# Blocks of x brought through three small buffers, and z of each column block made between the adjacency tiles of row 0

## The diff under test

x is loaded in sixteen blocks of 512 columns, in the order in which row 0 takes its columns, into three 256 KB buffers that are idle in row 0 (`x1`, `h`, `low`). The `raw` buffers hold tiles from the start. Two z blocks are made ahead; the others are made by TensorE after the tile two places before, and rounded and split by ScalarE and VectorE after the tile of the same place. Row 0 waits for one z block per tile. The constant loads go behind tile 3 and x block 4; the preparation of the weights, the mean of w1, the rounding of the identity and one memset of `h` move later in row 0, and GpSimd's load of x for row 0 waits until half of the row is done.

```diff
@@ -49,9 +49,9 @@
     NB = N // MB
     NS = NB // SB
     HALVES = 2 * NB
-    XLOADS = RAW
-    XCOLS = N // XLOADS
     LAST = F - 1
+    XRING = 3
+    AHEAD = 2
 
 
 
@@ -192,6 +192,9 @@
         dinv = sb("dinv", [P, NB * KC])
 
         wn_t = feat[:, 0:F]
+        x_ring = [x1[:, :, :].rearrange("p c f -> p (c f)"), h[:, :, :].rearrange("p c f -> p (c f)"),
+                  low[:, :]]
         g_raw = wide[:, :].rearrange("p (c f) -> p c f", c=KC)
 
         x1_back = z_hi[:, :, :, :].bitcast(fp32)
@@ -217,6 +220,7 @@
         s_wn = sem("wn_shifted")
         s_w = sem("weights_shifted")
         s_raw = [sem(f"raw_loaded{n}") for n in range(RAW)]
+        s_x = [sem(f"x_block_loaded{n}") for n in range(XRING)]
         s_zp = sem("z_in_psum")
         s_zh = sem("z_hi_ready")
         s_z = sem("z_ready")
@@ -263,34 +267,39 @@
 
         @block.sync
         def _(sp):
-            def load_x(n):
-                sp.dma_start(raw[:, n, 0:XCOLS], x_t[:, n * XCOLS:(n + 1) * XCOLS]).then_inc(s_raw[n], 16)
+            def load_x(i):
+                if i >= XRING:
+                    sp.wait_ge(s_zp, i - XRING + 1)
+                j = column(2 * i)
+                sp.dma_start(x_ring[i % XRING], x_t[:, j * MB:(j + 1) * MB]).then_inc(s_x[i % XRING], 16)
+            def load(used, n, tile):
+                if not (isinstance(used, int) and used + n < RAW):
+                    sp.wait_ge(s_lo, 2 * used + 2 * (n - RAW) + 2)
+                sp.dma_start(raw[:, n, :], tiles[bass.ds(tile, 1), :, :].rearrange("o p n -> p (o n)")
+                             ).then_inc(s_raw[n], 16)
 
             sp.dma_start(wn_t, w0_t[F:2 * F, :]).then_inc(s_wnld, 16)
             load_x(0)
+            load_x(1)
+            for n in range(RAW):
+                load(0, n, n)
+                if n + AHEAD <= RAW:
+                    load_x(n + AHEAD)
             sp.dma_start(ws_t[:, :], w0_t[0:F, :]).then_inc(s_const, 16)
             sp.dma_start(w1_sb[:, :], w1_t).then_inc(s_const, 16)
             sp.dma_start(ident[:, :], eye).then_inc(s_const, 16)
             sp.dma_start(b1_bc[:, :], b1.to_broadcast([P, F])).then_inc(s_const, 16)
             sp.dma_start(b0_col[:, :], b0).then_inc(s_const, 16)
             sp.dma_start(b0_last[:, :], b0[LAST:F, :].to_broadcast([P, 1])).then_inc(s_const, 16)
-            for n in range(1, XLOADS):
-                load_x(n)
-            def load(used, n, tile):
-                if not (isinstance(used, int) and used == 0):
-                    sp.wait_ge(s_lo, 2 * used + 2 * (n - RAW) + 2)
-                sp.dma_start(raw[:, n, :], tiles[bass.ds(tile, 1), :, :].rearrange("o p n -> p (o n)")
-                             ).then_inc(s_raw[n], 16)
-            for n in range(RAW):
-                sp.wait_ge(s_zp, (n + 1) * (NB // XLOADS))
-                load(0, n, n)
-            with sp.Fori(1, SB * NB // RAW) as quad:
+            for t in range(RAW, NB):
+                load(t - t % RAW, t % RAW, t)
+                if t > RAW:
+                    load_x(t)
+            with sp.Fori(NB // RAW, SB * NB // RAW) as quad:
                 for n in range(RAW):
                     load(quad * RAW, n, quad * RAW + n)
             for s in range(1, NS):
@@ -318,20 +327,20 @@
         def _(act):
 
             act.sem_inc(s_relu, 1)
-            for j in range(NB):
-                act.wait_ge(s_zp, j + 1)
-                nc.scalar.activation(z_hi[:, j, :, 0:LAST],
-                                     ps_z_v[j % len(ps_z)][:, :, 0:LAST],
+            def round_z(i):
+                act.wait_ge(s_zp, i + 1)
+                nc.scalar.activation(z_hi[:, column(2 * i), :, 0:LAST],
+                                     ps_z_v[i % len(ps_z)][:, :, 0:LAST],
                                      ACT.Copy).then_inc(s_zh, 1)
 
-            act.wait_ge(s_const, 6 * 16)
-            nc.scalar.activation(ident_r[:, :], ident[:, :], ACT.Copy).then_inc(s_idr, 1)
+            for i in range(AHEAD):
+                round_z(i)
 
             def split(done, t, hh):
 
                 if hh == 0:
 
-                    act.wait_ge(s_raw[t % RAW], (16 // RAW) * done + 16 * (t // RAW + 2))
+                    act.wait_ge(s_raw[t % RAW], (16 // RAW) * done + 16 * (t // RAW + 1))
                 q = 2 * done + 2 * t + hh
                 if not (isinstance(q, int) and q < RING):
 
@@ -380,6 +389,11 @@
                     used = base1(s) + r * row_tiles(s)
                     for k, u, q in row_halves(s):
                         split(used, k // 2, k % 2)
+                        if s + lo == 0 and q % 2 == 1 and q // 2 >= AHEAD:
+                            round_z(q // 2)
+                        if s + lo == 0 and q == HALVES - 4:
+                            act.wait_ge(s_const, 6 * 16)
+                            nc.scalar.activation(ident_r[:, :], ident[:, :], ACT.Copy).then_inc(s_idr, 1)
                         if u is None and s + lo > 0:
                             layer0_steps(USUAL, q, 2 * used,
                                          releases(s, r) if SB * s + lo > SB else None, row - 1)
@@ -436,14 +450,17 @@
 
             nc.vector.memset(z_hi[:, :, :, LAST:F].bitcast(fp32), 1.0)
             nc.vector.memset(z_lo[:, :, :, LAST:F].bitcast(fp32), 0.0)
-            nc.vector.memset(h[:, :, LAST:F], 0.0)
             nc.vector.memset(averager[:, :], 1.0 / F)
             nc.vector.memset(minus_half[:, :], -0.5).then_inc(s_fill, 1)
-            for j in range(NB):
-                dve.wait_ge(s_zh, j + 1)
+            def split_z(i):
+                dve.wait_ge(s_zh, i + 1)
+                j = column(2 * i)
                 nc.vector.tensor_tensor(z_lo[:, j, :, 0:LAST],
-                                        ps_z_v[j % len(ps_z)][:, :, 0:LAST],
+                                        ps_z_v[i % len(ps_z)][:, :, 0:LAST],
                                         z_hi[:, j, :, 0:LAST].bitcast(fp32), ALU.subtract).then_inc(s_z, 1)
+            for i in range(AHEAD):
+                split_z(i)
 
             def prepare_weights():
                 dve.wait_ge(s_const, 6 * 16)
@@ -565,8 +582,12 @@
                     used = base1(s) + r * row_tiles(s)
                     for k, u, q in row_halves(s):
                         split(used, k // 2, k % 2)
-                        if s + lo == 0 and q == FIRST // 2:
+                        if s + lo == 0 and q % 2 == 1 and q // 2 >= AHEAD:
+                            split_z(q // 2)
+                        if s + lo == 0 and q == FIRST + 4:
                             prepare_weights()
+                        if s + lo == 0 and q == HALVES - 1:
+                            nc.vector.memset(h[:, :, LAST:F], 0.0)
                         if u is None and s + lo > 0:
                             layer0_steps(USUAL, q, row - 1)
                         for v in range(s):
@@ -721,6 +742,8 @@
                         store_own(row - 1)
                     if s + lo > 0:
                         landed(s_x1st, s_x1free, row - 1)
+                    if s + lo == 0:
+                        pool.wait_ge(s_used, FIRST)
                     load_xt(row)
                     if bringing:
                         bring_back(range(0, 2 * SB, 2), used)
@@ -747,24 +770,26 @@
 
         @block.tensor
         def _(pe):
-            pe.wait_ge(s_wn, 1)
-            for j in range(NB):
-                n = j // (NB // XLOADS)
-                if j % (NB // XLOADS) == 0:
-                    pe.wait_ge(s_raw[n], 16)
-                if j >= len(ps_z):
-                    pe.wait_ge(s_z, j - len(ps_z) + 1)
+            def make_z(i):
+                pe.wait_ge(s_x[i % XRING], 16 * (i // XRING + 1))
+                if i >= len(ps_z):
+                    pe.wait_ge(s_z, i - len(ps_z) + 1)
                 for c in range(KC):
-                    k0 = (j * KC + c) * P - n * XCOLS
-                    last = nc.tensor.matmul(ps_z_v[j % len(ps_z)][:, c, :], raw[:, n, k0:k0 + P], wn_t,
+                    last = nc.tensor.matmul(ps_z_v[i % len(ps_z)][:, c, :],
+                                            x_ring[i % XRING][:, c * P:(c + 1) * P], wn_t,
                                             start=True, stop=True)
                 last.then_inc(s_zp, 1)
-            pe.wait_ge(s_const, 6 * 16)
-            pe.wait_ge(s_fill, 1)
-            nc.tensor.matmul(ps_mean[:, 0:F], averager[:, :], w1_sb[:, :], start=True, stop=True
-                             ).then_inc(s_wmean, 1)
+            pe.wait_ge(s_wn, 1)
+            for i in range(AHEAD):
+                make_z(i)
+            def average_w1():
+                pe.wait_ge(s_const, 6 * 16)
+                pe.wait_ge(s_fill, 1)
+                nc.tensor.matmul(ps_mean[:, 0:F], averager[:, :], w1_sb[:, :], start=True, stop=True
+                                 ).then_inc(s_wmean, 1)
 
             def high(acc, n, w, first):
 
@@ -814,10 +839,10 @@
                 with span(pe, lo, hi) as r:
```

(8 more changed lines are left out.)

## What the kernel has to compute

```python
# layer 0, with W (128 x 256) and b
neigh = adj @ x
x = layernorm(x + x @ W[:, :128].T + neigh @ W[:, 128:].T + b)
# layer 1, with W1 (128 x 128) and b1
A = adj + eye(n); D = A.sum(axis=1); dinv = where(D > 0, D ** -0.5, 0)
x = layernorm(x + relu((dinv[:, None] * A * dinv[None, :]) @ (x @ W1.T + b1)))
```

## The kernel as it stood

| | before |
|---|---|
| time, median of 3 | 1535.53 us (1533.92 to 1535.55) |
| span of the profiled execution (its own time) | 1535.5 us |
| TensorE busy, matmul (PE) / weight load (PEld) | 1487.5 us (97%) / 1215.2 us (79%) |
| VectorE / ScalarE / GpSimd busy | 1148.0 (75%) / 945.3 (62%) / 232.5 us (15%) |
| chain that ended last: PE, POOL, DVE, issue, ACT, DMA | 80%, 6%, 5%, 4%, 3%, 1% |
| ScalarE split of a half tile (`a_hi`), mean | 1059 ns |
| VectorE split of a half tile (`a_lo`), mean | 1223 ns |
| median from issue to landing: tile, 1 MB load of x | 4.9 us, 10.5 us |
| DMA rate over the span | 310 GB/s |

### Profiler output for the unedited kernel

How to read it: one execution, slowest core, us unless ns; L and a number is a source line. 1 busy time by engine, 2 the same in 40 slices (tenths; PEclk the granted TensorE clock), 3 DMA queues, 4 the chain that set the end, 5 groups by cost and what they waited for, 6 DMA issues and landing times.

```text
span 1535.5 us, 21303 instructions
## 1 busy us (share of the span) xinstructions
PE 1487.5 (97%) x6658; PEld 1215.2 (79%) x6658; DVE 1148.0 (75%) x1355; ACT 945.3 (62%) x1050; POOL 232.5 (15%) x279
## 2 busy tenths in 40 slices
PE   7999999999999999999999999999999999998996
PEld 6877788888888888888888888888888887776764
DVE  5988897877879767776776776766766766878785
ACT  5777675665757555565656565555555554767665
POOL 0011100101010102010010200200200222243342
PEclk9999999999999999999999999999999999999998
DMA  8988997988879788877877786786787898888883
GB/s 307 391 346 343 357 373 293 345 325 327 343 275 383 291 298 297 321 291 293 327 290 297 292 323 258 276 324 254 290 304 274 331 378 309 301 316 305 298 315 132
DMA packets 72530, 475.80 MB, mean 310 GB/s; under 512 B 9200, under 2 KB 10352, under 8 KB 18736
## 3 DMA queue, kind: packets, MB, share of 16 engines
q1 hardware_dynamic: 62016, 441.02, 76.0%
q0 software_dynamic: 10480, 34.35, 6.3%
HBM read 458.03 MB, written 17.30 MB: 310 GB/s over the span
## 4 chain that ended last, share of the span: by engine, by line
PE 80%; POOL 6%; DVE 5%; issue 4%; ACT 3%; DMA 1%; SPq 0%; DVEq 0%; ACTq 0%; POOLq 0%
PE acc L773 40%; PE acc L778 20%; PE ps_late L773 11%; PE ps_late L778 6%; DVE a_lo L477 2%; POOL pow_out L660 2%; ACT a_hi L340 1%; ACT wide L405 1%; POOL pow_in L657 1%; DVE stats L490 1%; PE acc L789 1%; POOL shift L656 1%; POOL shift L663 1%; PE ps_hw L804 1%; DVE h L598 1%
## 5 line engine op out<-in xcount | busy, mean ns | idle before, releaser
L477 DVE TENSOR_TENSOR a_lo<-raw,a_hi 128x1024 fp32r<-128x1024 f32 x832 | 1005.2, 1223 | 321.5 <-ACT a_hi L340 282.5
L340 ACT ACTIVATE a_hi<-raw 128x1024 fp32r<-128x1024 f32 x832 | 866.5, 1059 | 442.8 <-PE acc L778 364.7
L773 PE MATMUL acc<-a_hi,z_lo 128*128 128x512 f32 x1024 | 405.6, 396 | 1.7 <-ACT a_hi L340 1.7
L773 PE MATMUL acc<-a_hi,z_hi 128*128 128x512 f32 x1024 | 398.9, 390 | 0.0
L778 PE MATMUL acc<-a_lo,z_hi 128*128 128x512 f32 x1024 | 317.2, 391 | 4.8 <-DVE a_lo L477 4.3
L773 PE MATMUL acc<-a_hi,g_lo 128*128 128x512 f32 x640 | 253.9, 397 | 7.0 <-ACT a_hi L340 7.0
L773 PE MATMUL acc<-a_hi,g_hi 128*128 128x512 f32 x640 | 250.0, 391 | 0.0
L778 PEld LDWEIGHTS acc<-a_lo,z_hi 128*128 128x128 f32 x1024 | 191.2, 188 | 49.7 <-DVE a_lo L477 10.3
L773 PEld LDWEIGHTS acc<-a_hi,z_lo 128*128 128x128 f32 x1024 | 192.3, 188 | 44.7 <-issue 2.6
L773 PEld LDWEIGHTS acc<-a_hi,z_hi 128*128 128x128 f32 x1024 | 192.4, 188 | 42.2 <-issue 2.9
L778 PE MATMUL acc<-a_lo,g_hi 128*128 128x512 f32 x640 | 201.4, 396 | 14.4 <-DVE a_lo L477 13.5
(11 more groups left out here) (83 smaller groups left out, 617.3 us busy)
## 6 DMA issues: line engine op xcount, KB each, us to landing
raw<-tiles SPq DMA_DIRECT2D x416, 1024.0 KB, 4.9
low_spill<-low POOLq DMA_DIRECT2D x35, 256.0 KB, 3.3
low<-low_spill POOLq DMA_DIRECT2D x20, 256.0 KB, 3.3
raw<-x_t SPq DMA_DIRECT2D x4, 1024.0 KB, 10.5
wide<-x_t POOLq DMA_DIRECT2D x16, 256.0 KB, 3.7
x_spill<-x POOLq DMA_DIRECT2D x15, 256.0 KB, 2.7
z_hi<-x_spill POOLq DMA_DIRECT2D x15, 256.0 KB, 5.3
z_lo<-low_spill POOLq DMA_DIRECT2D x15, 256.0 KB, 6.0
```

Of the source, the lines that this page charges most:

```text
L340: nc.scalar.activation(a_hi[:, n, :, :], raw[:, t % RAW, hh * HALF * MB:(hh + 1) * HALF * MB] .rearrange("p (c m) -> p c m", c=HALF), ACT. ...
L477: nc.vector.tensor_tensor(a_lo[:, n, :, :], raw[:, t % RAW, hh * HALF * MB:(hh + 1) * HALF * MB] .rearrange("p (c m) -> p c m", c=HALF), a ...
L773: nc.tensor.matmul(acc[:, :], part[:, c, :], a_hi[:, n, c, :], start=first and c + k == 0, stop=False)
```

## Forecast, written ahead of the run

The prediction took row 0's wait for all sixteen z blocks, then TensorE, as the bound: 9.5 + 44.1 + 12.5 + 1 = 67.1 us for row 0 against 71.4, a gain of 4.3 us, giving 1531.3 us (range 1529.0 to 1535.8).

## On the chip

New time over old: 1.0014, so close to no change.

The changed kernel takes 1536.97 us against 1534.97 us for the kernel before (medians of 18 each), a ratio of 1.0014 with a 95% interval of 1.0007 to 1.0020: 2.0 us slower, where 4.3 us less were forecast. The times stand 1.5 to 2.0 us above the spans of the same executions.

What follows compares the result with a forecast made beforehand.

Steps and rivals of the forecast that it cites:

- DMA should keep up; the constants eat part of the buffer.: Loads in row 0: a column needs 360 GB/s against up to 434; constants ahead of tile 4 eat buffer; no time added.
- The rival that the prediction named: Start of row 0: tile 0 lands at 12 us, constants starve TensorE by 4 us; kernel 1537.8 us; slower given 0.09.
- The first product at 9.5 us.: Start of row 0: tile 0 lands at 8.4 us, a split takes 1.06 us, first product at 9.5 instead of 27.24 us.
- 44.1 + 12.5 + 1 us from the first product on: Row 0 after its first product: 44.1 us as before, 12.5 us for fourteen z blocks, 1 us for handovers.
- An earlier end of row 0 counts in full: After row 0: TensorE carries most of the chain, so the 4.3 us gained there shortens the kernel in full.

## Review

### Why the prediction was wrong

The forecast was 1531.3 us, 4.3 us less than before, because row 0's last product, that with x, would start at 67.1 us instead of 71.4 us. The kernel took 1536.97 us, 2.0 us more than before, and in three profiles this product started at 71.25, 72.45 and 73.62 us (in the chain of waits, as the 71.4 us).

The main cause of the outcome, that the changed kernel is slower than the kernel before and not faster: two constant loads of 128 single numbers each, which the change puts between tile 3 and tile 4 in the load queue. From 18 to 22 us, where they land, the stream ran at 317 and 377, at 218 and 309, and at 109 and 287 GB/s in the three profiles; tile 4 and x block 5 came late, and TensorE, which in the new order needs them there, waited 0.73, 1.13 and 2.04 us. With the same numbers brought inside another load and all else kept but the place of one copy, the kernel took 1535.35 us against 1538.13 us side by side, 2.8 us less, and went from 1.0011 to 0.9992 of the kernel before. The place of the copy was not tried by itself; with the copy left alone and all six constant loads moved behind tile 7, the kernel took 1535.85 us against 1538.4 us.

These loads explain the sign, but not the whole miss at row 0. In the first profile the first product came 1.8 us later than forecast, the low clock took 1.4 us, and TensorE waited 0.3 us for a z block and 0.7 us for x block 5: 4.2 us together, as much as row 0's product with x was late against the forecast (71.25 against 67.1 us).

**"DMA should keep up; the constants eat part of the buffer."** This step failed, with its size put at nothing in the sum. The bytes did keep up (around 400 GB/s from 8 us on, except in the dip), but there was little buffer to eat: in the first profile ScalarE waited for each of tiles 0 to 4 as it landed, by 1.0 to 2.3 us. The rival that the prediction named, tile 0 landing at 12 us and the constants starving TensorE by 4 us, had the right mechanism in too large pieces: tile 0 was there by 8.9 to 11.0 us, and the waits for x block 5 were 0.73 to 2.04 us. That its 1537.8 us comes near the 1536.97 us measured is in part luck, since it left out the clock. The Trainium skill, "DMA: Bandwidth & Descriptors", section Specifications, gives 512 B as the least transfer for full rate and says that smaller ones are read, modified and written; the runs agree with it behind tile 3, where loads of 4-byte pieces made the dip and loads of rows of 512 bytes and more left the stream at 336 GB/s or more, but not at the start of the kernel before, where four loads of such rows alone left 102 GB/s from 6 to 8 us. Why the engines idle in the dip no run shows.

**"The first product at 9.5 us."** It came at 10.1 to 12.2 us in three profiles of the changed kernel. From 4 to 8 us the stream ran at 325 GB/s in the first of them, not at the 377 GB/s and more that were carried over from loads of longer rows, and tile 0 was complete at 10.1 us. Whether the shorter rows are the reason no run shows. Between 0.6 and 2.7 us of the 4.3 us went here.

**A term left out: the clock.** In the first profile TensorE waited 3.29 us for tile 0; the granted clock then stood at 0.50 (the 1.2 GHz level), and the first tile took 4.2 us instead of 2.76, 1.4 us more. The Trainium skill, "TensorE: Matmul & The Clock Gate", Part 1, says that the throttled state is the default and that activity lifts it; the trace agrees, since 14 filling products in that wait (the weights with themselves, into an idle bank) kept the clock at 1.00, with the first tile's products 0.23 us apart. But they alone gained nothing (1538.93 us against 1538.4): the time went into waits for z block 2 and x block 5.

**A term left out: the order within a tile.** Each z block's rounding and rest stand behind the two splits of its own tile on ScalarE and VectorE. In a profile without the small loads, in which the clock stayed up, TensorE waited 1.65 us for z block 2 behind tile 2's splits. In the changed kernel itself the slow first tile hides most of it.

**"44.1 + 12.5 + 1 us from the first product on"** (row 0's products as before, the fourteen z blocks between them, and handovers). This held once the waits are taken off: in that same profile row 0's product with x stood 69.53 - 10.38 = 59.15 us behind the first product, of which 1.65 us is that wait; 57.5 us against 57.6 forecast. **"An earlier end of row 0 counts in full"** held within about a microsecond: in all twenty profiles the span behind this product was 1462.9 to 1465.5 us long, while its start moved from 69.5 to 74.1 us. In the pair side by side, 3.0 us at row 0 were 1.7 us in the span.

What is left of the idea: the old order loses to the same constant loads. With only its constants moved behind the loads of x, the kernel before took 0.9985 of its time; with the single numbers brought inside another load, 0.9993, with row 0's product with x at 69.64 us, level with 69.53 us for the interleaved order. So interleaving was worth 0.7 us beside a kernel so mended (1535.17 against 1535.82 us, intervals overlapping), which the runs cannot tell from nothing. In that interleaved profile 0.9 us of the forecast lies in the late first product and 1.65 us in the wait for z block 2. Four attempts to take these terms away together, with the constants moved or packed, filling products and the z work ahead of the splits, ended at 0.9991 to 1.0007 of before: no version ran that kept tile 0 early, the clock up, the z work ahead of the splits and the stream unbroken at once, and whether row 0's product with x can start at 67 us stays open.

### What to carry to other kernels

Before moving loads, look at what each one does to the stream around it: a slow stretch in the profile before (85 and 140 GB/s here) has an owner that will move along, and two loads of half a kilobyte in 4-byte pieces can cost as much (2.8 us) as a megabyte in rows (2.5 us at 420 GB/s). Putting such numbers into a neighbouring load's rows is a layout matter and paid 2.8 us in the changed kernel; the old kernel with its constants merely moved behind the large loads had the lowest ratio of all, 0.9985. When a start is interleaved, count the buffer in tiles that have landed and not in rate over demand, and price a wait of TensorE together with the low clock that can follow it. Putting the small work that the next tile needs ahead of that tile's large work took the wait for it away, but no run gained time by it here.

### What the runs showed of the hardware

- Two loads of 0.5 KB, each of 128 pieces of 4 bytes, slow a stream of about 420 GB/s at each place that was tried, by an amount that changes from execution to execution: 317 and 377, 218 and 309, 109 and 287 GB/s behind tile 3 with the four larger constants beside them, 172 and 271, 87 and 271 GB/s with all six constants behind tile 7, and 72 and 210 GB/s from 2 to 6 us when only these two are issued from another engine's queue at the start (224 and 247 GB/s there without them). The Trainium skill, "DMA: Bandwidth & Descriptors", section "Issuing engines are not separate DMA queues", says that loads of all issuing engines run on the same 16 DMA engines and interleave; the moved dip agrees with it.
- In the dip the DMA engines' busy share falls with the rate (0.33 at 87 GB/s, 0.52 at 109, against 1.00 at 415): much of the cost is engines that stand idle, and a sum of bytes does not show it. It is not all of it, for in their busy time too they move less, 109 GB/s at a share of 0.52 where 415 GB/s at 1.00 would give 216.
- TensorE's clock stayed at 1.00 after waits of 2.23 and 1.69 us in the kernel before and stood at 0.50 after one of 3.29 us. The wait alone does not tell it: in another profile of the changed kernel 0.50 also followed one of 2.04 us, while with 14 filling products ahead of tile 0 the clock stayed at 1.00 after one of 2.53 us, with the products 0.23 us apart. In the profile with the wait of 2.04 us, after an earlier one of 1.72 us, products of 512 columns started 0.43 us apart instead of 0.23, though the clock column showed 1.00 there, so the starts are the surer sign:

```profile
10.63 0.63 PE L798 MATMUL acc<-a_hi,z_hi 128*128 128x512 f32 x1
11.06 0.63 PE L798 MATMUL acc<-a_hi,z_lo 128*128 128x512 f32 x1
...
16.77 0.40 PE L798 MATMUL acc<-a_hi,z_hi 128*128 128x512 f32 x1
17.00 0.40 PE L798 MATMUL acc<-a_hi,z_lo 128*128 128x512 f32 x1
```
